# The load stage of a gated cross-attention stack, merged into its first attention

## The chip, the cores and the metric
One core of a Trainium2 chip runs the whole program. The metric is the time of one execution in microseconds (us); the kernel before took 2623.2 us, the median of three runs (2621.74 to 2623.68). TensorE (PE, with PEld for its weight loads), VectorE (DVE), ScalarE (ACT) and GpSimd (POOL) compute; SyncE (SP) issues the transfers here. Engines run their own instruction streams in order and meet at semaphores.

## The reference
The input x has 32 x 64 = 2048 rows of 512 numbers, the context as many. Four layers follow, each a gated cross-attention and a gated feed-forward on a normalized x. Only the first attention is touched:

```
xn  = layernorm(x)
q   = rmsnorm(xn @ Wq.T) * q_norm_w     # 32 heads of 128
k   = rmsnorm(ctx @ Wk.T) * k_norm_w    # 8 heads, each for 4 query heads
v   = ctx @ Wv.T
x   = x + tanh(g_xattn[0]) * softmax(q k' / sqrt(128) + mask) v @ Wo.T
```

Attention runs inside each block of 64 rows. x and the context are needed transposed (features on the partitions), since the products contract over the 512 features.

## The kernel before
All large products are made of bf16 pairs: a float32 number is split into a high part (a bf16 copy, made by ACT or POOL) and a low part (the number minus its high part, made by DVE or POOL), and three matmuls (high-high, high-low, low-high) make one product.

**The load stage** (`load_phase`, L171) brings in x in 4 blocks of 4 tiles (128 rows each, 1 MB a block) and the transposed context in 4 pieces (L191, L193), then the weights of head group 0 (L166, 2.5 MB). For each block of x DVE takes moments (`dve_moments`, L107: statistics L110, aggregation L115, variance L118), POOL raises the variance to the power -1/2 (L99), DVE normalizes four tiles (L126), PE transposes them (L142) through two PSUM banks, ACT makes the high part (L149), DVE the low one (L133). The context's high part is ACT's (L229), its low part half POOL's (L211), half DVE's (L248). A barrier ends the stage.

**The first attention** (`attention0_phase`, L261) then splits the weights of group 0 in ten chunks of 512 columns (ACT L621, DVE L743) and works through 32 items: 8 head groups by 4 row blocks, `per` = 8 items to a pass, 4 passes. The loop (`run`, L328) is a real one over three passes, with the fourth written out behind it. Ahead of it, item (0,0) gets its front: k and v (`project_kv`, L434), q (`project_q`, L450), k transposed (`turn_k`, L460), sums of squares (L472), scores (L486).

**An item's body** holds the back of this item and the front of the next, interleaved by hand on each engine. PE (L529): k and v of the next item; this item's probabilities transposed (`turn_probs`, L495); two q heads; values mixed (L508); the other two q heads; k transposed; values mixed; one output tile (`project_out`, L524); squares and scores; three output tiles. ACT evicts in the same order (`kv_out` L561, `probs_out` L586, `q_out` L574, `heads_out` L593, `keys_out` L597, `exponent` L581). DVE (L715): `softmax_sum` (L656), low parts (L664, L680, L669, L673, L686), `queries_squared` (L706), `softmax_front` (L644 to L651), and `add_out` (L712), which adds output tiles to x and frees their PSUM banks. POOL (L394): `normalize` (L383), `key_factor` (L388), four, three and three chunks of the next group's weights (`split_weights`, L373, L375), `query_factor` (L392). The products pass through a ring of three PSUM banks: a product may start once the third one before it has been freed by DVE.

SP loads the next group's weights into the one staging tile when the group before has been split (L356, L359).

## Time and profile before

| | us |
|---|---|
| median of 3 runs | 2623.2 |
| the profiled execution | 2622.39 |
| its span (first to last instruction) | 2620.6 |
| PE busy (share of the span) | 2305.3 (88%) |
| DVE busy | 1859.2 (71%) |
| ACT busy | 1300.1 (50%) |
| POOL busy | 1093.6 (42%) |

The profile is of one execution. It lists busy time by engine, then groups of instructions by their source line, each with its number, its mean duration and the idle time of its engine ahead of it with what ended it ("<-DVE a_w L743"; "issue" is a wait for nothing that the profile shows). The trace can also be read as a timeline, where a row gives the start, the time from there to the end of the last of its instructions, the engine, line and operation, the tiles (out<-in), their shape, how many instructions are merged, and in brackets the idle time before. Durations of neighbours overlap a little, since an engine starts an instruction before the one before it has fully drained.

### The profile page before, as it was taken

What the parts mean: (1) busy time and instruction counts of PE and PEld (TensorE: products, weight loads), DVE (VectorE), ACT (ScalarE), POOL (GpSimd) and SP (SyncE); (2) the same over time, 40 slices, a digit from 0 to 9 for tenths busy, and PEclk for the clock granted to TensorE, in tenths of its full rate; (3) what the DMA queues carried; (4) which work ended last, traced back from release to release, by engine and by line L of the source; (5) the groups of instructions that cost most, each with busy time, mean ns of one, the idle gap of its engine ahead of it and who ended that gap; (6) DMA issues with size and microseconds to landing.
All of it is one profiled execution on the core that took longest, in us unless ns stands there. A gap on an engine that the chain in (4) does not pass through costs nothing. (4 is left out here: it accounts for less than half of the span.)

```text
span 2620.6 us, 42900 instructions
## 1 busy us (share of the span) xinstructions
PE 2305.3 (88%) x16316; PEld 1260.3 (48%) x16496; DVE 1859.2 (71%) x3032; ACT 1300.1 (50%) x2526; POOL 1093.6 (42%) x900
## 2 busy tenths in 40 slices
PE   2899999999999999778878896758988987899998
PEld 1555555555555555445535453324444444334444
DVE  6576767777676776557757986638888884887765
ACT  3344444444444444344524344646767764556665
POOL 2233333323233321213334442545565554466665
PEclk9999999999999999888979998879999998899999
DMA  4110101010101000110010000010000000210000
GB/s 169 41 41 2 41 2 42 1 41 2 41 2 41 1 33 1 36 48 25 9 63 5 9 1 31 1 39 25 17 20 22 17 13 2 85 61 17 17 17 17
DMA packets 25714, 72.01 MB, mean 27 GB/s; under 512 B 3170, under 2 KB 12002, under 8 KB 23324
## 3 DMA queue, kind: packets, MB, share of 16 engines
q1 hardware_dynamic: 25500, 69.14, 7.4%
q8 instruction: 137, 2.24, 0.4%
q14 instruction: 77, 0.63, 0.1%
HBM read 63.89 MB, written 4.19 MB: 26 GB/s over the span
## 5 line engine op out<-in xcount | busy, mean ns | idle before, releaser
L524 PE MATMUL a_ring<-a_w,a_ot 128*128 128x512 bf16 x1504 | 337.2, 381 | 2.0 <-issue 0.3
L450 PE MATMUL a_ring<-x_high,a_w 128*128 128x512 bf16 x961 | 296.9, 380 | 1.6
L3136 PE MATMUL f_ring<-f_xt,f_wgu 128*128 128x512 bf16 x877 | 229.6, 381 | 3.1 <-DVE f_part L3299 0.6
L3299 DVE SCALAR_TENSOR_TENSOR f_part<-f_ring,f_s_cols,f_part 128x512 f32<-128x512 f32 x224 | 167.9, 749 | 89.5 <-ACT f_part L3209 86.5
L524 PEld LDWEIGHTS a_ring<-a_w,a_ot 128*128 128x128 bf16 x1536 | 146.0, 98 | 175.0 <-issue 9.7
L392 POOL TENSOR_TENSOR a_q_r<-a_q_se,a_minus_half 128x16 f32<-128x16 f32 x32 | 92.8, 2900 | 328.6 <-DVE a_q_se L706 328.6
L3209 ACT ACTIVATE f_part<-f_ring,f_s_cols 128x512 f32<-128x512 f32 x224 | 153.2, 685 | 117.7 <-PE f_ring L3136 117.6
L3073 POOL TENSOR_TENSOR f_part<-f_part 128x512 f32<-128x512 f32 x112 | 159.4, 1424 | 117.8 <-DVE f_part L3299 117.8
L450 PE MATMUL a_ring<-x_low,a_w 128*128 128x512 bf16 x512 | 194.6, 380 | 1.8 <-issue 0.2
L434 PE MATMUL a_ring<-a_w,ctx_high 128*128 128x256 bf16 x1024 | 172.4, 275 | 25.0 <-DVE a_w L743 21.8
L581 ACT ACTIVATE a_sc<-a_sc 128x1024 f32<-128x1024 f32 x32 | 33.8, 1057 | 314.5 <-DVE a_sc L651 314.5
L3149 PE MATMUL f_out<-f_wd,f_h 128*128 128x512 bf16 x657 | 178.3, 379 | 4.4 <-POOL f_h L3078 3.2
L383 POOL TENSOR_TENSOR a_sc<-a_sc,a_rden 128x1024 f32<-128x1024 f32 x32 | 60.8, 1901 | 275.1 <-DVE a_rden L658 275.1
L2581 POOL TENSOR_TENSOR a_qe<-a_qe,a_rqsum 128x1024 f32<-128x1024 f32 x64 | 121.7, 1901 | 126.6 <-DVE a_rqsum L2888 126.6
L450 PEld LDWEIGHTS a_ring<-x_high,a_w 128*128 128x128 bf16 x1024 | 100.3, 98 | 120.6 <-issue 7.6
L669 DVE TENSOR_TENSOR a_q<-a_ring,a_q 128x512 bf16<-128x512 f32 x128 | 88.3, 690 | 85.9 <-ACT a_q L575 85.5
L434 PE MATMUL a_ring<-a_w,ctx_low 128*128 128x256 bf16 x512 | 140.8, 275 | 0.0
L574 ACT ACTIVATE a_q_sq<-a_ring 128x512 f32<-128x512 f32 x128 | 76.4, 597 | 124.9 <-PE a_ring L450 124.9
L3136 PEld LDWEIGHTS f_ring<-f_xt,f_wgu 128*128 128x128 bf16 x896 | 85.6, 98 | 108.4 <-issue 4.7
L2867 DVE TENSOR_REDUCE a_nmax<-a_k 128x2 f32<-128x1024 f32 x64 | 78.3, 1223 | 71.1 <-PE a_k L2628 71.0
L434 PEld LDWEIGHTS a_ring<-a_w,ctx_high 128*128 128x128 bf16 x1024 | 98.5, 99 | 51.7 <-issue 22.6
L2783 ACT ACTIVATE a_qe<-a_qe 128x1024 f32<-128x1024 f32 x64 | 67.7, 1057 | 95.5 <-DVE a_qe L2877 95.5
(378 smaller groups left out, 5490.5 us busy)
## 6 DMA issues: line engine op xcount, KB each, us to landing
staged<-in_w SPq DMA_DIRECT2D x8, 2560.0 KB, 23.1
staged<-in_f_w SPq DMA_DIRECT2D x14, 768.0 KB, 4.0
x_res<-in_x SPq DMA_DIRECT2D x4, 1024.0 KB, 10.1
ctx_f<-in_ctxT SPq DMA_DIRECT2D x4, 1024.0 KB, 14.7
e_c_f<-in_ctx SPq DMA_DIRECT2D x8, 512.0 KB, 3.4
last_rows_f<-in_ctx SPq DMA_DIRECT2D x16, 256.0 KB, 2.9
last_ct<-in_ctxT SPq DMA_DIRECT2D x16, 256.0 KB, 2.7
out_x<-x_res SPq DMA_DIRECT2D x16, 256.0 KB, 2.0
```

The lines of the kernel that those rows point to most:

```text
L392: nc.gpsimd.tensor_tensor(q_r[:], q_se[:], minus_half[:], ALU.pow).then_inc(rq_ready, 1)
L434: last = nc.tensor.matmul(out[:, j * KVCOLS:(j + 1) * KVCOLS], env.ct[a][:, c, t * P:(t + 1) * P], wg[b][:, WKV0 + c * KVCOLS:WKV0 + (c + ...
L450: last = nc.tensor.matmul(out[:], wg[a][:, cols:cols + HD0], env.xt[b][:, c, (k % NS) * W:(k % NS + 1) * W], start=(c == 0 and i == 0), st ...
L524: last = nc.tensor.matmul(out[:], ot[a][:, h, t * P:(t + 1) * P], wg[b][:, WO0 + h * D:WO0 + (h + 1) * D], start=(h == 0 and i == 0), stop ...
L669: nc.vector.tensor_tensor(q[1][:, :, h, :], bank(n, k, QI + h)[:].rearrange("p (b s) -> p b s", s=S), q[0][:, :, h, :], ALU.subtract)\
L2581: nc.gpsimd.tensor_tensor(e, e, rqsum[:, n].unsqueeze(3).broadcast_to([P, 2, H3, HD3]), ALU.mult)\
L2867: nc.vector.tensor_reduce(nmax[:, t % 2, :, m], k_ps[:], AX.X, ALU.max, negate=True)\
L3073: nc.gpsimd.tensor_tensor(part[:, s % 2, i, 0, :], part[:, s % 2, i, 0, :], part[:, s % 2, i, 1, :], ALU.add).then_inc(summed, 1)
L3136: last = nc.tensor.matmul(bank(key)[:], wgu[:, c, i, k * P:(k + 1) * P], xt[p][:, n % 2, k, :], start=(p == 0), stop=(p == 1))
L3149: last = nc.tensor.matmul(out_ps[t][:], h[a][:, s % 3, t * P:(t + 1) * P], wd[b][:, c, :], start=(c == 0 and p == 0), stop=(c == C3 - 1 an ...
L3209: nc.scalar.activation(part[:, s % 2, i, k // 2, :], bank(key)[:], ACT.Copy, scale=s_cols[:, c, i, k:k + 1]).then_inc(act_out, 1)
L3299: nc.vector.scalar_tensor_tensor(acc, bank(key)[:], s_cols[:, s % C3, i, k:k + 1], acc, ALU.mult, ALU.add).then_inc(dve_out, 1)
```

## The change
`StepNorm` and `load_phase` go; everything they did is put into `attention0_phase`, with these differences:

- SP issues pieces in another order: x block 0, context columns of block 0, the k/v part of the first weights, the q part, x block 1, constants, context 1, x 2, context 2, output weights, x 3, and context 3 once context 0 has been split. The context comes by row block, in slices of 512 columns, not by feature chunk.
- The staging places are the second weight pair (`w_split[1]`) and `ot`, which are not used yet; normalized tiles lie in the rest of `w_split[1]` and in `pt`; transposed x goes to the banks of `heads` and `scores` (blocks 0 and 1) or to `k_turned` (blocks 2 and 3).
- Moments are taken for two tiles at a time. Normalizing moves from DVE to ACT (`row`: x times the factor plus a centre, which DVE makes from mean and factor with `centres`).
- The low part of the whole context is POOL's, one block at a time (`ctx_low`). POOL also splits the first output weights, chunk by chunk as in `split_weights` (`split_out_weights`); the other first weights stay ACT's and DVE's (`first_weights`, `first_weights_low`, one 512-column chunk at a time as before).
- Blocks 0 and 1 of x are normalized and transposed ahead of the loop, blocks 2 and 3 inside items (0,0) and (0,1), one tile at a time through the one bank `k_turned`: a tile's transposition waits for the low part of the tile before it.
- The first pass is written out; the loop covers two passes.

- PE's first products wait for the part that they need: k and v of item (0,0) for the two k/v chunks and context 0, q for the four q chunks, items (0,1) to (0,3) for their context block, the first output product for POOL's four chunks.

New helpers left out below: `x_high` and `x_low` are the high and low part of one transposed tile (as L149 and L133), `ctx_high(n)` and `ctx_low(n)` those of one context block (2048 columns; for block 2 in two instructions each), `row_factors(p)` is POOL's power for two tiles, `moments(p)` is `dve_moments` for tiles 2p and 2p+1, `load_x`, `load_ctx`, `load_first` are one transfer each (two for context 2).

```diff
-class StepNorm:
...
-def load_phase(nc, env, d, normalize):
...
+        FRONT = 2 * ST
+        def turned_x(t):
+            return x_bank[t % 4] if t < FRONT else k_turned[:]
+        def normed_x(t):
+            return normed[t % 4] if t < FRONT else normed[t % 2]
+        def late_block(n, k):
+            return k + 2 if isinstance(n, int) and n == 0 and k < 2 else None
...
-            with eng.Fori(0, PASSES0 - 1) as n:
+            for k in range(per):
+                body(0, k, True)
+            with eng.Fori(1, PASSES0 - 1) as n:
...
+            sp.dma_start(gates[:], d["gates"]).then_inc(gates_in, 16)
+            load_x(0)
+            load_ctx(0)
+            load_first(WKV0, WO0, first_kv)
+            load_first(WQ0, WKV0, first_q)
+            load_x(1)
+            sp.dma_start(qkw_in[:], d["qk_norm_w"]).then_inc(const_in, 16)
             sp.dma_start(mask[0:S, :], d["mask"]).then_inc(const_in, 16)
             sp.dma_start(mask[S:P, :], d["mask"]).then_inc(const_in, 16)
-            sp.dma_start(qkw_in[:], d["qk_norm_w"]).then_inc(const_in, 16)
-            sp.wait_ge(first_ready, 10)
+            load_ctx(1)
+            load_x(2)
+            load_ctx(2)
+            load_first(WO0, WALL0, first_o)
+            load_x(3)
+            sp.wait_ge(c_low_done, 1)
+            load_ctx(3)
+            sp.wait_ge(first_ready, 6)
+            sp.wait_ge(out_ready, 4)
             sp.dma_start(w_f[:], d["w0"][1]).then_inc(w_in, 16)
...
+                if late_block(n, k - 1) == 3:
+                    pool.wait_ge(x_turned, NT)
...
                 if front:
                     query_factor(m + 1)
+                if late_block(n, k) == 2:
+                    row_factors(6)
+                    row_factors(7)
+            row_factors(0)
+            row_factors(1)
+            ctx_low(0)
+            row_factors(2)
+            row_factors(3)
+            ctx_low(1)
             key_factor(0)
+            ctx_low(2)
+            split_out_weights(0)
+            split_out_weights(1)
+            row_factors(4)
+            row_factors(5)
             query_factor(0)
+            split_out_weights(2)
+            split_out_weights(3)
+            ctx_low(3)
+            pool.wait_ge(c_low_done, NS)
             run(pool, body)
...
+            def turn_x(t):
+                pe.wait_ge(xn_ready, t + 1)
+                if t >= FRONT:
+                    pe.wait_ge(x_low_done, t)
+                elif t >= 4:
+                    pe.wait_ge(x_low_done, t - 3)
+                for c in range(KC):
+                    last = nc.tensor.transpose(turned_x(t)[:, c * P:(c + 1) * P],
+                                               normed_x(t)[:, c * P:(c + 1) * P], env.ident[:])
+                last.then_inc(x_turned, 1)
             def body(n, k, front):
                 ahead = (n, k + 1) if k < per - 1 else (n + 1, 0)
+                late = late_block(n, k)
                 if front:
                     project_kv(*ahead)
+                if late:
+                    pe.wait_ge(seq_ready, k + 1)
+                    turn_x(late * ST)
                 turn_probs(n, k)
+                if late:
+                    turn_x(late * ST + 1)
                 if front:
                     project_q(*ahead, range(0, 2))
+                if late:
+                    turn_x(late * ST + 2)
                 mix_values(n, k, 0)
+                if late:
+                    turn_x(late * ST + 3)
                 if front:
                     project_q(*ahead, range(2, 4))
+                if late:
+                    pe.wait_ge(x_low_done, late * ST + ST)
                 if front:
                     turn_k(*ahead)
                 mix_values(n, k, 1)
...
                 project_out(n, k, range(1, ST), front)
             pe.wait_ge(const_set, 2)
+            pe.wait_ge(made, 2)
+            for t in range(0, ST):
+                turn_x(t)
             project_kv(0, 0)
+            for t in range(ST, 2 * ST):
+                turn_x(t)
+            pe.wait_ge(first_ready, 6)
             project_q(0, 0, range(H0))
             turn_k(0, 0)
             q_squares(0, 0)
+            pe.wait_ge(x_low_done, FRONT)
             score(0, 0)
             run(pe, body)
...
+            def row(t):
+                act.wait_ge(centre_ready, t // 2 + 1)
+                if t >= FRONT:
+                    act.wait_ge(x_turned, t - 1)
+                elif t >= 4:
+                    act.wait_ge(x_turned, t - 3)
+                nc.scalar.activation(normed_x(t), env.x[:, t, :], ACT.Identity, scale=rstd[:, t:t + 1],
+                                     bias=centre[:, t:t + 1]).then_inc(xn_ready, 1)
...
             def body(n, k, front):
                 ahead = (n, k + 1) if k < per - 1 else (n + 1, 0)
+                late = late_block(n, k)
+                if late:
+                    row(late * ST)
+                    row(late * ST + 1)
                 if front:
                     for h in range(2):
                         kv_out(*ahead, h)
+                if late:
+                    x_high(late * ST)
                 probs_out(n, k)
+                if late:
+                    row(late * ST + 2)
+                    x_high(late * ST + 1)
+                    row(late * ST + 3)
                 if front:
                     for h in range(2):
                         q_out(*ahead, h)
+                if late:
+                    x_high(late * ST + 2)
                 heads_out(n, k, 0)
+                if late:
+                    x_high(late * ST + 3)
                 if front:
                     for h in range(2, 4):
                         q_out(*ahead, h)
...
                 if front:
                     exponent(*ahead)
...
+            act.wait_ge(gates_in, 16)
+            nc.scalar.activation(env.tg[:], gates[:], ACT.Tanh).then_inc(tanh_done, 1)
+            ctx_high(0)
+            first_weights((4, 5), first_kv)
+            for t in range(0, ST):
+                row(t)
+            for t in range(0, ST):
+                x_high(t)
+            first_weights(range(0, 4), first_q)
+            ctx_high(1)
+            for t in range(ST, 2 * ST):
+                row(t)
             act.wait_ge(qkw_ready, 1)
             for h in range(2):
                 kv_out(0, 0, h)
-            for h in range(H0):
-                q_out(0, 0, h)
+            for t in range(ST, 2 * ST):
+                x_high(t)
+            q_out(0, 0, 0)
+            q_out(0, 0, 1)
+            ctx_high(2)
+            q_out(0, 0, 2)
+            q_out(0, 0, 3)
             keys_out(0, 0)
+            ctx_high(3)
             exponent(0, 0)
+            act.wait_ge(c_low_done, 3)
             run(act, body)
...
             def body(n, k, front):
                 ahead = (n, k + 1) if k < per - 1 else (n + 1, 0)
+                late = late_block(n, k)
                 softmax_sum(n, k)
                 if front:
                     for h in range(2):
                         kv_low(*ahead, h)
                     keys_squared(*ahead)
+                if late:
+                    x_low(late * ST)
                 probs_low(n, k)
+                if late:
+                    x_low(late * ST + 1)
                 if front:
                     keys_scaled(*ahead)
                     for h in range(2):
                         q_low(*ahead, h)
+                if late:
+                    x_low(late * ST + 2)
                 heads_low(n, k, 0)
+                if late:
+                    x_low(late * ST + 3)
                 if front:
                     for h in range(2, 4):
                         q_low(*ahead, h)
...
                 if front:
                     queries_squared(*ahead)
                     softmax_front(*ahead)
+                if late == 2:
+                    moments(6)
+                    moments(7)
                 add_out(n, k, range(1, ST))
...
+                if late == 2:
+                    centres(6)
+                    centres(7)
+            moments(0)
+            moments(1)
+            centres(0)
+            centres(1)
+            first_weights_low((4, 5), 0)
+            moments(2)
+            moments(3)
+            for t in range(0, ST):
+                x_low(t)
+            first_weights_low(range(0, 4), 2)
+            centres(2)
+            centres(3)
+            dve.wait_ge(const_in, 48)
+            nc.vector.tensor_scalar(qkw[:], qkw_in[:, 0:1], qkw_in[:, 1:2], float(np.sqrt(HD0)),
+                                    ALU.mult, ALU.mult).then_inc(qkw_ready, 1)
             for h in range(2):
                 kv_low(0, 0, h)
             keys_squared(0, 0)
+            for t in range(ST, 2 * ST):
+                x_low(t)
             keys_scaled(0, 0)
             for h in range(H0):
                 q_low(0, 0, h)
             keys_low(0, 0)
+            moments(4)
+            moments(5)
             queries_squared(0, 0)
             softmax_front(0, 0)
+            centres(4)
+            centres(5)
+            dve.wait_ge(tanh_done, 1)
             run(dve, body)
...
```

## Rows read from the trace of the kernel before
**Rows 1.** Busy time by stretch of one loop item: us, PE, PEld, DVE, ACT, POOL.
```profile
124.00:155.50 31.50, 31.26 (x259) 18.41 (x260) 23.04 (x33) 13.76 (x32) 11.54 (x10) 1.00 0.01 2
```
**Rows 2.** Timeline of the load stage.
```profile
6.99 2.47 DVE L110 BATCH_NORM_STATS2 a_norm_stats<-x_res 128x6 f32<-128x512 f32 x4 [6.99 <-DMA x_res<-in_x]
...
10.24 1.03 POOL L99 TENSOR_TENSOR a_norm_rstd<-a_norm_var_eps,a_norm_minus_half 128x4 f32<-128x4 f32 x1 [8.71 <-DVE a_norm_var_eps L118]
...
16.33 1.28 DVE L133 TENSOR_TENSOR x_low<-a_norm_turned,x_high 128x512 bf16<-128x512 f32 x2
...
37.75 1.90 ACT L229 ACTIVATE ctx_high<-ctx_f 128x2048 bf16<-128x2048 f32 x1
...
49.34 4.06 POOL L211 TENSOR_TENSOR ctx_low<-ctx_f,ctx_high 128x2048 bf16<-128x2048 f32 x1 [5.48 <-ACT ctx_high L229]
51.09 6.66 DVE L248 TENSOR_TENSOR ctx_low<-ctx_f,ctx_high 128x2048 bf16<-128x2048 f32 x2 [2.90 <-ACT ctx_high L229]
```
**Rows 3.** DMA rate in 40 slices of 3 us from the span's start.
```profile
GB/s 54 304 377 398 416 418 421 453 421 410 3 0 0 0 0 0 0 0 0 0 11 0 0 294 422 164 0 3 0 0 5 0 0 0 0 0 0 5 0 0
```
**Rows 4.** Timeline from the stage boundary to the first transposed keys.
```profile
59.54 4.77 ACT L621 ACTIVATE a_w<-staged 128x512 bf16<-128x512 f32 x9
...
62.34 6.10 DVE L743 TENSOR_TENSOR a_w<-staged,a_w 128x512 bf16<-128x512 f32 x10
...
68.58 0.58 PE L434 MATMUL a_ring<-a_w,ctx_high 128*128 128x256 bf16 x2 [21.75 <-DVE a_w L743]
...
86.62 0.60 PE L460 MATMUL a_k_turned<-ident,a_k_n 128*128 128x128 f32 x4
```
**Rows 5.** Timelines of POOL, DVE, ACT and PE around the first item's softmax.
```profile
91.35 2.90 POOL L392 TENSOR_TENSOR a_q_r<-a_q_se,a_minus_half 128x16 f32<-128x16 f32 x1 [12.02 <-DVE a_q_se L706]
101.99 1.90 POOL L383 TENSOR_TENSOR a_sc<-a_sc,a_rden 128x1024 f32<-128x1024 f32 x1 [7.74 <-DVE a_rden L658]
...
104.96 0.61 POOL L373 CAST a_w<-staged 128x512 bf16<-128x512 f32 x1
105.65 1.16 POOL L375 TENSOR_TENSOR a_w<-staged,a_w 128x512 bf16<-128x512 f32 x1
...
94.29 1.23 DVE L644 TENSOR_TENSOR a_sc<-a_scores,a_q_r 128x1024 f32<-128x1024 f32 x1 [3.02 <-POOL a_q_r L392]
...
99.32 1.06 ACT L581 ACTIVATE a_sc<-a_sc 128x1024 f32<-128x1024 f32 x1 [10.17 <-DVE a_sc L651]
...
101.30 0.40 ACT L561 ACTIVATE a_k_f<-a_ring 128x256 f32<-128x256 f32 x1
...
103.95 1.63 PE L495 MATMUL a_scores<-ident,a_sc 128*128 128x128 f32 x8 [4.78 <-POOL a_sc L383]
```
**Rows 6.** Timeline of PE: the same step (L495) of later items.
```profile
137.11 1.04 PE L495 MATMUL a_scores<-ident,a_sc 128*128 128x128 f32 x8
...
168.54 1.04 PE L495 MATMUL a_scores<-ident,a_sc 128*128 128x128 f32 x8
...
358.54 1.09 PE L495 MATMUL a_scores<-ident,a_sc 128*128 128x128 f32 x8 [0.61 <-POOL a_sc L383]
...
863.44 1.04 PE L495 MATMUL a_scores<-ident,a_sc 128*128 128x128 f32 x8
894.79 1.04 PE L495 MATMUL a_scores<-ident,a_sc 128*128 128x128 f32 x8
```
**Rows 7.** DVE's timeline at item (0,0)'s end, and at the loop's jump.
```profile
131.06 2.06 DVE L712 SCALAR_TENSOR_TENSOR x_res<-a_ring,tanh_gates,x_res 128x512 f32<-128x512 f32 x3
...
354.99 1.22 DVE L656 TENSOR_REDUCE a_den<-a_sc 128x16 f32<-128x1024 f32 x1 [1.89 <-issue]
```
**Rows 8.** Later lines: count, duration ns min/median/max, first and last start.
```profile
L1150 ACT ACTIVATE e_tiles<-x_res,e_shift,e_rstd x16: 797/807/814, 1108.5 to 1281.8; 128x512 f32<-128x512 f32 x16
...
L935 POOL TENSOR_TENSOR e_rstd<-e_var_eps,e_minus_half x8: 695/700/702, 1107.5 to 1279.2; 128x2 f32<-128x2 f32 x8
```
**Rows 9.** Page, DMA queues: packets, MB, share of 16 engines.
```profile
q8 instruction: 137, 2.24, 0.4%
```

More of the change, by code:

```diff
@@ L365, in _ @@
         def _(pool):
+            nc.gpsimd.memset(env.ident[:], 0.0).then_inc(zeroed, 1)
+            nc.gpsimd.memset(env.ones[:], 1.0).then_inc(made, 1)
+            pool.wait_ge(zeroed, 1)
+            nc.gpsimd.affine_select(out=env.ident[:], in_=env.ident[:], compare_op=ALU.not_equal, fill=1.0, base=0,
+                                    pattern=[[-1, P]], channel_multiplier=1).then_inc(made, 1)
             nc.gpsimd.memset(minus_half[:], -0.5).then_inc(const_set, 1)
@@ L421, in project_kv @@
                 if first:
-                    pe.wait_ge(first_ready, 10)
-                elif k % NS == 0:
+                    pe.wait_ge(first_ready, 2)
+                if isinstance(n, int) and n == 0 and k < NS:
+                    pe.wait_ge(c_low_done, k + 1)
+                if not first and k % NS == 0:
                     pe.wait_ge(w_ready, 2 * n + k // NS)
@@ L713, in add_out, with moments, centres, x_low @@
                                                    ALU.mult, ALU.add).then_inc(free, 1)
+            def moments(p):
+                dve.wait_ge(x_in[p // 2], 16)
+                if p >= 2:
+                    dve.wait_ge(mv_done, p - 1)
+                for t in (2 * p, 2 * p + 1):
+                    last = nc.vector.bn_stats(stats[:, t % 4, :], env.x[:, t, :])
+                last.then_inc(stats_done, 1)
+                dve.wait_ge(stats_done, p + 1)
+                nc.vector.memset(pace[:], 0.0)
+                for t in (2 * p, 2 * p + 1):
+                    last = nc.vector.bn_aggr(mv[:, t, :], stats[:, t % 4, :])
+                last.then_inc(mv_done, 1)
+                dve.wait_ge(mv_done, p + 1)
+                nc.vector.tensor_scalar(var_eps[:, 2 * p:2 * p + 2], mv[:, 2 * p:2 * p + 2, 1], EPS, None, ALU.add)\
+                    .then_inc(var_ready, 1)
+            def centres(p):
+                dve.wait_ge(rstd_ready, p + 1)
+                nc.vector.scalar_tensor_tensor(centre[:, 2 * p:2 * p + 2], mv[:, 2 * p:2 * p + 2, 0], -1.0,
+                                               rstd[:, 2 * p:2 * p + 2], ALU.mult, ALU.mult).then_inc(centre_ready, 1)
+            def x_low(t):
+                dve.wait_ge(x_high_done, t + 1)
+                nc.vector.tensor_tensor(env.xt[1][:, :, t * P:(t + 1) * P],
+                                        turned_x(t).rearrange("p (c q) -> p c q", c=KC),
+                                        env.xt[0][:, :, t * P:(t + 1) * P], ALU.subtract).then_inc(x_low_done, 1)
+            def first_weights_low(chunks, done):
+                for i, c in enumerate(chunks):
+                    cols = slice(c * CHUNK0, (c + 1) * CHUNK0)
+                    dve.wait_ge(first_high, done + i + 1)
+                    nc.vector.tensor_tensor(w_split[0][1][:, cols], w_f[:, cols], w_split[0][0][:, cols], ALU.subtract)\
+                        .then_inc(first_ready, 1)
             def body(n, k, front):
                 ahead = (n, k + 1) if k < per - 1 else (n + 1, 0)
+                late = late_block(n, k)
                 softmax_sum(n, k)
@@ L3391, in build @@
         with ExitStack() as outer:
-            env.staged = Staged(nc, outer, d, [p for p in ("a0", "a1", "a2", "f2", "a3") if p in phases])
+            env.staged = Staged(nc, outer, d, [p for p in ("a1", "a2", "f2", "a3") if p in phases])
             quant = QuantStart(nc, outer, env, d)
@@ L3397, in build @@
                 env.ct = env.cth, env.ctl = high, low
[L3398 to L3405 removed]
+                with nc.sbuf_tensor("x_high", [P, KC, T], BF16) as high, \
+                        nc.sbuf_tensor("x_low", [P, KC, T], BF16) as low:
+                    env.xt = high, low
+                    attention0_phase(nc, env, d)
                 if "a1" in phases:
```

240 lines of the change are left out of this document (69 added, 171 removed).

## The prediction

> **What bounds the kernel now.** I read the busy time by stretch first. In a loop item PE is busy 31.3 of 31.5 us, DVE 23, ACT 14, POOL 12 [rows 1]: PE is the bound, the others have slack in sum. The timeline gives the beat: the probabilities of item (0,1) are turned at 137.11, those of the next item at 168.54, so 31.43 us an item in the loop; in the written-out last pass 863.44 and 894.79 give 31.35 [rows 6]. Ahead of the loop it is otherwise. The first projection starts at 68.58, after 21.75 us of PE idleness, and item (0,0)'s probabilities are turned at 103.95 [rows 4, 5], though the transfers, running at about 0.41 MB/us, had all landed by about 30 us [rows 3]. So the first 104 us are a chain of DVE, ACT and POOL, and the change cuts there. I use the first turning of probabilities (before: 103.95) as the mark: how much earlier is it, and what do the items behind it pay?
>
> **Ahead of the mark.** The durations are those of [rows 2, 4, 5, 8]; positions are us from the span's start.
>
> *Transfers.* x block 0 comes first, as before: 6.99 [rows 2]. At 0.41 MB/us a megabyte takes 2.55 us, so context 0 lands at 9.5, the k/v weights at 10.8, the q weights at 13.4, x 1 at 15.9, context 1 at 18.5, the rest by 33, ahead of every use (x 2 is wanted at 49, context 3 at 47). SP's waits for context 0 and for the weights hold up only transfers that come well before their use: group 1's weights are issued at about 61 and take 6.5 us; POOL wants them at 70.
>
> *Is SBUF shared?* DVE's two subtractions of 2048 columns took 6.66 us from 51.09 while a POOL subtraction ran from 49.34 to 53.40 [rows 2]. From 53.40 to 57.75 is 4.35 us, 2.17 each: the first one simply waited. So I let a DVE operation with two SBUF operands wait for the POOL one that runs. That speaks against this change, which hands all four 4.06 us subtractions of the context to POOL. The Trainium skill, GPSIMD Engine Reference, section Specifications, says so too: the two engines share SBUF interfaces, with contention for DVE instructions with two SBUF inputs. The page gives no duration; by its rule the mark would be where I put it, without it as in rival A.
>
> *To block 1.* Four tiles of moments took 3.25 us to the power's start [rows 2], two take 1.75. ACT: context 0's high part 9.5 to 11.4 (1.90), k/v chunks to 12.5 (0.53 each), four rows at 0.8 to 15.6 (L1150 is such an operation [rows 8]). POOL: context 0's low part 11.5 to 15.6. DVE: the two k/v low chunks wait for that, then 0.61 each: 16.9. PE turns four tiles by 17.3 and projects k, v to about 24; nobody waits for that. DVE goes on: moments of block 1, 3.5 us, to 20.4; four low parts of x at 0.64 [rows 2] to 22.9. ACT has meanwhile done x high, the q chunks (20.1) and context 1 (22.0), so POOL subtracts context 1 from 22.1 to 26.2, and DVE's four q chunks wait for it: 26.2 to 28.7. Centres: 29.0.
>
> *To the queries.* ACT: rows of block 1 to 32.0, two k/v evictions (101.30 minus 100.28, 1.1 each [rows 5]) to 34.2, four x high parts to 36.3. PE: turnings behind the rows, then q from 33.0, 12 matmuls a head at 0.216 (kv and q took 18.0 us before, some 5 of them at half clock [rows 4]), so heads end at 35.7, 38.8, 41.4, 44.4 with a little for the ring. ACT evicts a head in three passes, 1.75: 38.0, 40.6; context 2 in two halves, 42.6; then 44.4, 46.2. DVE follows: keys' low part at 48.8.
>
> *POOL's queue.* Context 2's low part 42.7 to 47.4, with DVE's turns between; two output chunks at 1.8 (0.61 and 1.16 [rows 5]) to 51.1; factors of block 2 at 0.70 [rows 8] behind DVE's moments(4), (5) (48.8 to 52.35), so 53.15. Only then `query_factor`, 2.90: 56.1. Before, it could start 0.2 us after its input.
>
> *To the mark.* `softmax_front` is four passes in 5.0 us (94.29 to 99.32). Two of them have two SBUF operands, and POOL now has two more output chunks (3.7) and context 3 (4.1) behind the factor: the last pass ends between 62.2 and 66.3, as DVE gets its turn before or after context 3. Exponent 1.1, sum and reciprocal 1.5, `normalize` 1.9 and not before context 3 is done: the mark falls at 68.3 to 70.9. I take 69.5, **34.5 us earlier**. Bounds: 60 if nothing on DVE ever waits for POOL; 76 if the q projection runs at half clock (5 us) and POOL's small factors also queue behind long operations.
>
> **Behind the mark.**
> - Item (0,0). Four tiles are turned through one bank. Four transposes are 0.60 on PE [rows 4]. The first tile lies in PE's wait for the probabilities. Each next one waits for ACT's (0.6) and DVE's (0.69) part of the one before. Say q heads 0, 1 end at A. Tile 3 is turned and values mixed by A+1.4, but ACT evicts q head 1 first (to A+1.85), then the tile (A+2.45), DVE subtracts by A+3.2: PE stands 1.8 and goes on at A+3.85 instead of A+0.83, +3.0. Tile 2 costs 0.6 and a wait of 0.7. Sum **+4.3**.
> - `moments(6)`, `moments(7)` stand on DVE ahead of the three `add_out`. Those start at 131.06, as soon as the softmax front is through, and the next item's k/v projection waits for the first: its bank comes free at 131.8, just when PE arrives, so there is no cover [rows 7]. The two moments are 3.5 us, the centres 0.3 ahead of the next sum: **+3.6**.
> - Item (0,1): tile 1 now lies in PE's full beat. 0.6, a wait of 1.0 ahead of tile 2, 0.6, and again 3.0: **+5.2**.
> Bounds for the three: 8 if all waits are covered, 20 if each tile's round is bare.
> - The loop. Written-out items are 0.08 us shorter: eight, 0.6. One jump becomes a plain entry. DVE stood 1.89 us at a jump [rows 7], of which 1.4 reached PE (358.54 is 254.6 behind 103.95, that is 33.16, seven beats of 31.43 and 1.4); one more jump and the loop's end together cost 2.0 up to 863.44, so an end costs 0.6, and I take an entry at that: 0.8. **-1.4**. Bounds: 0 and -2.
> - At no cost: PE's waits for context 1 to 3 and for the output weights (all done by 66, used after 54, 98 or later; only the output weights, ready at 61, come near, and their product starts at about 83). POOL's wait for the last turning is met an item earlier. The 16.4 us of context work are off the mark's chain except as counted. SBUF places are dead ones.
>
> **Sum.** -34.5 + 4.3 + 3.6 + 5.2 - 1.4 = -22.8. The profiled execution took 2622.4 (1.8 more than its span), so 2599.6; the median lies 0.8 above it: **2600.4**.
>
> **Rivals.**
> - A: POOL hardly delays DVE. Then moments of block 1 start at 15.9, the q chunks don't wait (-4.3), the query factor ends at 50.4, context 3 at 58.2, the mark falls at 60.1: -43.8 + 11.7, about 2591. For it: only long POOL operations are seen to hold DVE. Against: the 6.66 us.
> - B: the new queues cost more. The mark at 76 and the items 16 instead of 13: -28 + 16 - 1 = -13, about 2610. For it: ACT and DVE serve two chains in a fixed order, and PE's idleness drops its clock; the first turning after 4.78 us idle took 1.63 instead of 1.04 [rows 5, 6].
> - C, slower: code. All code comes by DMA, 2.24 MB in 137 packets of 16 KB [rows 9], and the first pass is now written out. DVE's 1.89 us at the jump [rows 7] show what a fetch not made in time costs. An item with 259 matmuls and 260 weight loads [rows 1] is two or three such packets for PE alone: some 19 for eight items, bare 36 us, so 2600.4 + 36 = 2636. It decides from 23 us of bare fetches on. Against: the written-out last pass is faster, not slower [rows 6]. The Trainium skill, Runtime: NRT & Kernel Launch, section Instruction fetch mechanics, has the same: straight code is fetched ahead, a taken branch stalls.
> - D: no gain. The merged stage turns out as serial as the two, through POOL's queue: 32 us of work with waits for ACT. It would need the mark at 92: 2623.
>
> **Chances.** My forecast (2594 to 2606) 0.5, A 0.2, B 0.2, C 0.04, D 0.06. The range leaves out C, D and the outer edges of A and B: 2587 to 2614. What can be told from no change is about 0.2%, 5.2 us. Faster by more: 0.91; within: 0.05; slower: 0.04.
>
> **What would show it.** The first L495-like turning near 69.5; PE idle before it for some 8 us, put down to POOL's `normalize`; the query factor ending near 56; DVE's q chunks ending 2 to 3 us after POOL's context 1. Items: 41 us from the mark to the second turning of probabilities (33.2 before), 37 to the third, then 31.4. PE waiting 1 to 2 us for `x_low` some three times, and 3.5 us for `add_out` once. Wrong if the mark lies past 80, if later items lose their beat, or if PE shows idle "issue" in the first pass.

## The result, and the profile after

The changed kernel took 2600.73 us (median of 4 runs, 2599.61 to 2608.64) against 2623.44 (4 runs, 2621.74 to 2626.01): ratio 0.9919, 95% interval 0.9898 to 0.994. A second series of five gave 2605.20 (2601.28 to 2608.74) against 2625.12, ratio 0.992 (0.9907 to 0.9934). So it is about 20 us faster, with more scatter than before. The profiled execution is one of the long ones, 2608.64 with a span of 2606.9.

PE's timeline of the first items, changed kernel (`turn_probs` is now L425, `turn_x` L468, `project_kv` L364):

```profile
65.65 1.09 PE L468 MATMUL a_k_turned<-ident,a_w 128*128 128x128 f32 x4 [7.63 <-issue]
68.24 1.97 PE L425 MATMUL a_scores<-ident,a_sc 128*128 128x128 f32 x8 [1.50 <-POOL a_sc L291]
...
81.12 1.08 PE L468 MATMUL a_k_turned<-ident,a_w 128*128 128x128 f32 x4 [2.06 <-DVE x_low L753]
105.85 0.59 PE L364 MATMUL a_ring<-a_w,ctx_high 128*128 128x256 bf16 x2 [3.42 <-DVE x_res L727]
...
114.40 1.04 PE L425 MATMUL a_scores<-ident,a_sc 128*128 128x128 f32 x8
...
150.72 1.04 PE L425 MATMUL a_scores<-ident,a_sc 128*128 128x128 f32 x8
...
182.15 1.04 PE L425 MATMUL a_scores<-ident,a_sc 128*128 128x128 f32 x8
...
1063.92 1.85 PE L425 MATMUL a_scores<-ident,a_sc 128*128 128x128 f32 x8 [4.68 <-POOL a_sc L291]
```

The mark is at 68.24 (103.95 in [rows 5]), item (0,0) lasts 46.16 us to the next turning (33.16 in [rows 6]), item (0,1) 36.32 (31.43), then the beat is back (31.43 from 150.72 to 182.15). The last turning stands at 1063.92; in the kernel before it is this row:

```profile
1082.41 1.97 PE L495 MATMUL a_scores<-ident,a_sc 128*128 128x128 f32 x8 [4.68 <-POOL a_sc L383]
```

Of 35.7 us won at the mark 18.5 are left there.

The first row above is one that the prediction had named as a sign against it: PE idle for "issue" in the first pass, 7.63 us. It is probably not late code. PE turns the first late tile there, and ACT normalizes that tile in the first of these two instructions, released by DVE's centres:

```profile
64.74 1.52 ACT L573 ACTIVATE a_w<-x_res,a_centre,a_rstd 128x512 f32<-128x512 f32 x2 [2.93 <-DVE a_centre L748]
```

PE starts 0.91 us after ACT does. In ctx3, mom45 and all2 (below) ACT starts this row at 60.94, 58.48 and 55.49, and PE its own 0.90 later each time. So PE follows ACT, and the 7.63 us end with the centres; the profile itself doesn't name that release.

DVE and POOL ahead of the mark:

```profile
12.40 4.75 DVE L761 TENSOR_TENSOR a_w<-staged,a_w 128x512 bf16<-128x512 f32 x2 [0.72 <-ACT a_w L565]
...
22.82 5.57 DVE L761 TENSOR_TENSOR a_w<-staged,a_w 128x512 bf16<-128x512 f32 x4
...
36.45 0.87 DVE L711 TENSOR_SCALAR a_k_n<-a_k_f,a_k_r 128x128 f32<-128x128 f32 x4
...
40.20 0.69 DVE L688 TENSOR_TENSOR a_q_sq<-a_q_sq 128x512 bf16<-128x512 f32 x1
...
44.75 0.68 DVE L684 TENSOR_TENSOR a_q<-a_ring,a_q 128x512 bf16<-128x512 f32 x1
45.39 1.98 DVE L688 TENSOR_TENSOR a_q_sq<-a_q_sq 128x512 bf16<-128x512 f32 x1
...
56.35 1.59 DVE L661 TENSOR_TENSOR a_sc<-a_sc,a_mask 128x1024 f32<-128x1024 f32 x1
...
60.64 4.08 DVE L748 SCALAR_TENSOR_TENSOR a_centre<-a_mv,a_rstd 128x2 f32<-128x2 f32 x2
64.65 1.21 DVE L671 TENSOR_REDUCE a_den<-a_sc 128x16 f32<-128x1024 f32 x1
```

```profile
11.92 4.08 POOL L267 TENSOR_TENSOR ctx_low<-a_w,ctx_high 128x2048 bf16<-128x2048 f32 x1 [0.44 <-ACT ctx_high L585]
...
21.96 4.07 POOL L267 TENSOR_TENSOR ctx_low<-a_w,ctx_high 128x2048 bf16<-128x2048 f32 x1 [0.67 <-ACT ctx_high L585]
...
42.14 4.67 POOL L267 TENSOR_TENSOR ctx_low<-a_ot,ctx_high 128x1024 bf16<-128x1024 f32 x2 [6.99 <-ACT ctx_high L585]
...
52.15 2.90 POOL L300 TENSOR_TENSOR a_q_r<-a_q_se,a_minus_half 128x16 f32<-128x16 f32 x1
...
55.01 0.61 POOL L273 CAST a_w<-staged 128x512 bf16<-128x512 f32 x1
...
56.80 1.61 POOL L273 CAST a_w<-staged 128x512 bf16<-128x512 f32 x1
...
59.60 5.04 POOL L267 TENSOR_TENSOR ctx_low<-a_w,ctx_high 128x2048 bf16<-128x2048 f32 x1
```

Laid side by side the rows are one story: each DVE row with two SBUF operands that meets a POOL subtraction of the context is stretched to that one's end. Two chunks take 4.75 us instead of 1.3 (to 17.1, POOL ends at 16.0), four take 5.57 instead of 2.5 (POOL ends at 26.03). Even the two small centres, 128x2, take 4.08 (POOL ends at 64.64), and the softmax sum behind them starts at 64.65. Beside context 2 (42.14 to 46.81) the low part of a q head, with one operand in PSUM (`a_ring`), takes its usual 0.68, and the low part of the squares right behind it, with both operands in SBUF, 1.98 instead of 0.69.

Busy time of PE, PEld, DVE, ACT and POOL by stretch in item (0,0); the sixth figure behind the comma is the granted clock as a share of 2.4 GHz:

```profile
68.20:73.00 4.80, 4.76 (x18) 3.32 (x19) 3.50 (x7) 3.75 (x7) 3.76 (x5) 0.50 0.00 0
73.00:82.00 9.00, 6.95 (x40) 3.77 (x39) 7.01 (x11) 4.89 (x9) 4.15 (x5) 0.88 0.00 0
82.00:90.00 8.00, 8.00 (x43) 3.74 (x42) 2.50 (x5) 3.68 (x7) 0.00 (x0) 0.85 0.01 2
90.00:106.00 16.00, 12.58 (x129) 6.76 (x128) 12.73 (x25) 2.96 (x5) 4.30 (x3) 0.97 0.01 2
106.00:114.40 8.40, 8.40 (x53) 6.51 (x52) 2.96 (x7) 2.93 (x9) 1.90 (x1) 0.66 0.00 0
```

The clock drops from 2.4 to 1.2 GHz three times: ahead of the mark, around the 2.06 us wait at 81, and after the 3.42 us wait at 105.85, where the k/v projection takes 8.1 us (105.85 to 113.96) instead of 5.2. One minus the clock, times the stretch, gives 2.4 + 1.1 + 1.2 + 2.9 = 7.6 us, without the fourth row, whose drop lies in PE's own wait (102.42 to 105.85, clock 0.87) and costs nothing; in the kernel before, item (0,0) lost 1.7 this way (33.16 us at 0.95).

### The profile page after: what moved, and what is told of

Its sections match the earlier page's. It is cut to its first block and busy times, and to the rows that moved or that the text cites. A ratio compares the mean times of both kernels' runs of the same rounds, so it can differ in the third digit from the quotient of the medians.

```text
span 2606.9 us, 42675 instructions
## 1 busy us (share of the span) xinstructions
PE 2328.9 (89%) x16496; PEld 1264.7 (49%) x16496; DVE 1853.8 (71%) x3026; ACT 1309.3 (50%) x2539; POOL 1113.3 (43%) x914
## 5 line engine op out<-in xcount | busy, mean ns | idle before, releaser
L456 PE MATMUL a_ring<-a_w,a_ot 128*128 128x512 bf16 x1536 | 343.9, 381 | 0.0
L380 PE MATMUL a_ring<-x_high,a_w 128*128 128x512 bf16 x1024 | 317.4, 382 | 0.0
L364 PE MATMUL a_ring<-a_w,ctx_high 128*128 128x256 bf16 x1024 | 174.7, 278 | 6.4 <-DVE x_res L727 5.5
L364 PE MATMUL a_ring<-a_w,ctx_low 128*128 128x256 bf16 x512 | 141.8, 277 | 0.0
L364 PEld LDWEIGHTS a_ring<-a_w,ctx_high 128*128 128x128 bf16 x1024 | 99.3, 99 | 33.5 <-DVE x_res L727 14.8
```

What stands on the lines that cost most here:

```text
L364: last = nc.tensor.matmul(out[:, j * KVCOLS:(j + 1) * KVCOLS], env.ct[a][:, c, t * P:(t + 1) * P], wg[b][:, WKV0 + c * KVCOLS:WKV0 + (c + ...
L380: last = nc.tensor.matmul(out[:], wg[a][:, cols:cols + HD0], env.xt[b][:, c, (k % NS) * W:(k % NS + 1) * W], start=(c == 0 and i == 0), st ...
L456: last = nc.tensor.matmul(out[:], ot[a][:, h, t * P:(t + 1) * P], wg[b][:, WO0 + h * D:WO0 + (h + 1) * D], start=(h == 0 and i == 0), stop ...
```

## The experiments

The marks of each profiled execution, in us, with the median of its runs; the kernel before ran beside them at 2625.1 (beside the changed kernel's second series, moments, port and unroll), 2624.3 (handoff to all) and 2622.6 (shift to noctx3). Ratios to it: unroll 0.9995 (0.9986 to 1.0004), moments 0.9903 (0.9888 to 0.9919), port 0.9901 (0.9886 to 0.9916), handoff 0.9898 (0.9883 to 0.9913), ctx3 0.9914 (0.9901 to 0.9928), mom45 0.9913 (0.99 to 0.9927), all 0.9871 (0.9856 to 0.9887), noctx3 0.9871 (0.9856 to 0.9886), shift 0.993 (0.9917 to 0.9944). Runs of different groups are best compared by these ratios.

| kernel | mark | item (0,0) | item (0,1) | last turning | median |
|---|---|---|---|---|---|
| changed | 68.24 | 46.16 | 36.32 | 1063.92 | 2600.7, 2605.2 |
| moments | 68.92 | 37.06 | 36.32 | 1055.17 | 2599.2 |
| port | 65.41 | 41.65 | 36.33 | 1056.13 | 2599.3 |
| unroll | 104.48 | 33.08 | 31.35 | 1081.63 | 2623.5 |
| handoff | 67.70 | 42.15 | 34.32 | 1056.91 | 2597.7 |
| ctx3 | 64.67 | 42.96 | 36.33 | 1056.83 | 2600.9 |
| mom45 | 65.24 | 43.03 | 36.31 | 1057.45 | 2601.1 |
| all | 59.19 | 41.47 | 34.32 | 1048.08 | 2590.9 |
| shift | 70.87 | 41.44 | 36.32 | 1061.47 | 2603.3 |
| all2 | 59.23 | 36.98 | 34.32 | 1043.17 | 2584.6 |
| noctx3 | 62.16 | 37.01 | 34.30 | 1046.21 | 2588.4 |

The mark itself varies a little. POOL's query factor ahead of it starts at 52.15 in the changed kernel, and at 52.84, 51.62 and 51.38 in moments, handoff and ctx3, whose edits all lie behind it. So 0.8 us of a shift of the mark can be chance.

**The changed kernel again.**

> The changed kernel, unaltered, in a second profiled execution. Theory 1: its profiled execution of 2608.6 us against 2599.6 to 2601.2 in the others is chance outside the first attention; then most of the 8 us lie behind the last turning of probabilities (1543.0 us from it to the end, against 1538.2 in the kernel before), the median is 2600 to 2601, and the marks (68.24, 114.40, 150.72, last 1063.92) return within 0.5. Theory 2: the 8 us are in item (0,0), whose 46.16 us hold 2.8 us of half-clock k/v projection and a half-clock turning; then the item is 3 us or more shorter in an execution near 2600.

2608.74 profiled, the marks 68.31, 114.51, 150.84 and 1063.90: the same execution to 0.1 us, item (0,0) at 46.20, and 1543.1 us from the last turning to the end. The median was 2605.2, not 2600 to 2601, so that the first median was at the low end. The 4.8 us lost behind the last turning are then no chance of one execution; but neither theory is excluded, since both profiled executions are long ones and the short ones left no trace.

**Unroll.** The kernel before with its first pass written out:

```diff
-            with eng.Fori(0, PASSES0 - 1) as n:
+            for k in range(per):
+                body(0, k, True)
+            with eng.Fori(1, PASSES0 - 1) as n:
```

> The kernel before, with its first pass written out and nothing else changed. The loop's term of the forecast says -1.4 us (eight beats 0.08 shorter, one jump made an entry). The trace of the changed kernel says about -0.7. The rival of slow code fetch says +23 to +36, with PE idle on issue in the first pass; a mark (first turning of probabilities) later than 103.95 by over 1 us would also speak for it.

Ratio 0.9995 (0.9986 to 1.0004). The last turning is 0.78 us earlier, no PE wait in the first pass is put down to issue, and written-out items take 31.35 to 31.42. Rival C (code fetch) is refuted. The mark came 0.53 us later, though nothing ahead of it was edited; from the mark to the last turning the run is 1.31 us shorter, 0.86 of it in the one interval where a jump became an entry (32.01 instead of 32.87). So the loop's term, 1.4, is about right.

**Moments.** `moments(6)`, `moments(7)` from ahead of `add_out` to behind the fourth late `x_low`; the centres stay ahead of `add_out`, and the factors go ahead of `query_factor`:

```diff
                 if late:
                     x_low(late * ST + 3)
+                if late == 2:
+                    moments(6)
+                    moments(7)
...
                 if late == 2:
-                    moments(6)
-                    moments(7)
-                add_out(n, k, range(1, ST))
-                if late == 2:
                     centres(6)
                     centres(7)
+                add_out(n, k, range(1, ST))
```

> The changed kernel with the moments of tiles 12 to 15 taken in a DVE gap of item (0,0) (behind x_low of the fourth late tile, where DVE stood 3.56 us) instead of ahead of the three add_out. Theory 1 (a stall costs its length and the clock that it loses): the 3.42 us wait for add_out and the 2.8 us of half-clock projection behind it both go, item (0,0) is about 40 us instead of 46.16, and the run about 6 us shorter. Theory 2 (the stall costs its length alone): 3.4 us shorter, the projection stays at 8.1 us. Theory 3 (the softmax chain binds as well): under 1 us, with PE waiting for POOL's normalize instead.

PE's timeline of this run:

```profile
100.30 0.38 PE L364 MATMUL a_ring<-a_w,ctx_high 128*128 128x256 bf16 x2 [0.20 <-DVE x_res L727]
...
105.98 1.04 PE L425 MATMUL a_scores<-ident,a_sc 128*128 128x128 f32 x8
```

The wait shrinks from 3.42 to 0.20 and the projection behind it from 8.1 to 5.2: theory 1, the stall costs its length and the clock. But the clock's part isn't fixed: behind the same wait of 3.4 us the projection took 8.1 us in handoff too, and 6.5 to 6.8 in port, ctx3, mom45 and shift, so 1.3 to 2.9 us on top of the wait. The item is 9.1 us shorter, 3.0 more than these two, because the half-clock stretch at 82 to 90 was missing too, though no edit touched it. That pointed to the clock's own chance, tested by shift. Against the changed kernel the run gained 1.5 or 6.0 by its two series, of which the second, 6.0, ran beside it; at the last turning, 8.75.

**Port.** POOL waits until DVE's q chunks are split:

```diff
             row_factors(3)
+            pool.wait_ge(first_ready, 6)
             ctx_low(1)
```

> The changed kernel with POOL's subtraction of context 1 held back until DVE has split the four q chunks. Theory 1 (a DVE operation with two SBUF operands waits for the POOL one that runs): the four chunks take 2.5 us instead of 5.57 from 22.82, the centres of block 1 come 3.0 us earlier, and the mark falls 2 to 3 us before 68.24. Theory 2 (the 5.57 us have another cause, the high parts or semaphores): the chunks take as long, the mark stays within 0.3 us. If POOL's own queue sets the mark instead, the centres move by 3.0 and the mark by under 1.

DVE's timeline:

```profile
22.76 2.49 DVE L762 TENSOR_TENSOR a_w<-staged,a_w 128x512 bf16<-128x512 f32 x4
25.16 0.22 DVE L749 SCALAR_TENSOR_TENSOR a_centre<-a_mv,a_rstd 128x2 f32<-128x2 f32 x2
```

5.57 has become 2.49 by keeping POOL away and by nothing else, the centres come 3.15 us earlier, the mark 2.83. Theory 1 as expected: the interference lies on the mark's chain and passes through nearly whole.

**Handoff.** The third late tile is turned between q heads 0 and 1 on PE, ACT and DVE alike:

```diff
-                    project_q(*ahead, range(0, 2))
-                if late:
-                    turn_x(late * ST + 2)
+                    project_q(*ahead, range(0, 1))
+                    turn_x(late * ST + 2)
+                    project_q(*ahead, range(1, 2))
```

> The changed kernel with the third late tile of items (0,0) and (0,1) turned between the q heads 0 and 1 instead of behind head 1, and its ACT and DVE parts behind those of head 0. Theory 1 (ACT serves the q head before the tile, and PE waits for the tile's round): PE's two waits of 2.06 us for x_low vanish, item (0,1) is 34.3 instead of 36.3 us, item (0,0) 2 us shorter or more where the lost clock comes back too; the run 4 to 5 us shorter. Theory 2 (the single PSUM bank itself is the limit, wherever the tile stands): the wait moves to head 1 or to the fourth tile and the items stay within 0.5 us.

Both waits of 2.06 are gone, and item (0,1) takes 34.32, 2.00 less (34.30 to 34.32 in every run with this edit). So the order in which ACT serves head and tile cost it, not the single bank. The 1.26 us wait for the second tile, which the edit leaves, stays. 2597.7 (2597.2 to 2597.9) lies below both series of the changed kernel.

**Ctx3.** `ctx_low(3)` from ahead of the loop to item (0,0), behind `key_factor`:

```diff
                     key_factor(m + 1)
+                if late_block(n, k) == 2:
+                    ctx_low(3)
+                    pool.wait_ge(c_low_done, NS)
...
             split_out_weights(3)
-            ctx_low(3)
-            pool.wait_ge(c_low_done, NS)
             run(pool, body)
```

> The changed kernel with POOL's subtraction of context 3 moved from ahead of the loop into item (0,0), behind normalize and key_factor. Theory 1 (context 3 holds DVE's two small centres for 4 us and with them the first softmax sum, and POOL's normalize behind it): the sum starts right behind the exponent, the centres take 0.2 us instead of 4.08, the mark falls 2 to 3 us before 68.24. Theory 2 (tiny DVE operations aren't held; the sum waited for something else): the mark stays within 0.5. In item (0,0) DVE's keys_scaled and q_sq parts would then wait for context 3 instead, without PE noticing.

DVE's timeline:

```profile
59.86 0.22 DVE L749 SCALAR_TENSOR_TENSOR a_centre<-a_mv,a_rstd 128x2 f32<-128x2 f32 x2
61.13 1.22 DVE L672 TENSOR_REDUCE a_den<-a_sc 128x16 f32<-128x1024 f32 x1 [1.05 <-ACT a_sc L544]
...
69.10 4.74 DVE L712 TENSOR_SCALAR a_k_n<-a_k_f,a_k_r 128x128 f32<-128x128 f32 x4
```

The centres take 0.22, the sum follows the exponent, the mark comes 3.57 earlier, a little more than expected; 0.77 of that is there already at the query factor, which the edit doesn't touch. The last clause was wrong: `keys_scaled` (4.74 us for four, 0.87 undisturbed) was held by the moved subtraction, and PE's wait for a tile grew from 2.06 to 2.44. The run, 2600.9, lies between the two series of the changed kernel and shows no gain of its own.

**Mom45.** `moments(4)`, `moments(5)` behind the q chunks, their factors behind context 1, `query_factor` behind the first output chunk. On DVE `moments(4)`, `moments(5)` go from behind `keys_low(0, 0)` to behind the q chunks, `centres(4)`, `centres(5)` from behind `softmax_front(0, 0)` to ahead of `keys_scaled(0, 0)`, and on POOL:

```diff
             ctx_low(1)
+            row_factors(4)
+            row_factors(5)
             key_factor(0)
...
             split_out_weights(0)
-            split_out_weights(1)
-            row_factors(4)
-            row_factors(5)
             query_factor(0)
+            split_out_weights(1)
             split_out_weights(2)
```

> The changed kernel with the moments of tiles 8 to 11 taken in DVE's gap behind the q chunks (3.85 us idle at 28.65), their factors right behind context 1 on POOL, and query_factor right behind the first output chunk. Theory 1 (the query factor waits for DVE's moments and for POOL's queue): it starts 2.5 to 3 us before 52.15, the mark falls 2 to 3 us before 68.24. Theory 2 (what is behind it on POOL, three output chunks and context 3, sets the mark, since normalize stands behind them): the factor comes earlier, the mark moves by under 1 us.

The factor started at 48.92 and the mark came at 65.24, both 3 us earlier, as theory 1 says. But the edit also takes the centres out from ahead of the softmax sum, and the run doesn't separate the two: `normalize` now started right behind context 3 (63.29), where before it had waited 1.65 us more for the sum, and only the other 1.4 us of the mark's gain are POOL's queue ending earlier. PE waited 5.07 us for `normalize`: POOL's queue is the next bound, which is theory 2's point.

**All.** The edits of moments, port, handoff, ctx3 and mom45 together, each as shown above.

> The five edits together (moments 6 and 7 in the gap, context 1 behind the q chunks, the third late tile between the heads, context 3 inside item (0,0), moments 4 and 5 early). If each gains what it gains alone and none covers another, the mark falls near 60 to 62, item (0,0) takes about 35 us, item (0,1) 34.3, and the run is 14 to 18 us shorter than the changed kernel's 2600 to 2605, about 2587. Rival: with the mark that early PE's k/v projection of item (0,1), or the next chain, covers part of it, and 3 us or more are missing.

The mark reached 59.19. Item (0,0) took 41.47 instead of 35, and 3.9 us of the run's gain are missing (2590.9 instead of 2587), as in the rival, though by a wait that it didn't name. PE and POOL tell why:

```profile
73.43 0.89 PE L470 MATMUL a_k_turned<-ident,a_w 128*128 128x128 f32 x4 [4.29 <-DVE x_low L757]
```

```profile
65.05 1.01 POOL L296 TENSOR_TENSOR a_k_r<-a_k_se,a_minus_half 128x4 f32<-128x4 f32 x1 [5.92 <-DMA staged<-in_w]
```

POOL waits for group 1's weights ahead of `key_factor`, which needs none of them. In the changed kernel they had landed by then; in ctx3 and mom45 the same wait was already there, with 3.15 and 2.92 us.

**All2.** That wait moved behind `key_factor` and context 3, in item (0,0) alone:

```diff
-                if k % NS == 0 and more:
+                first = late_block(n, k) == 2
+                if k % NS == 0 and more and not first:
                     pool.wait_ge(w_in, 16 * g)
...
-                if late_block(n, k) == 2:
+                if first:
                     ctx_low(3)
                     pool.wait_ge(c_low_done, NS)
+                    pool.wait_ge(w_in, 16 * g)
```

> The five edits together, and POOL's wait for group 1's weights in item (0,0) moved behind key_factor and context 3. Theory 1 (in the run of the five edits POOL stood 5.92 us for the weights ahead of key_factor, and context 3 then held DVE's keys_scaled, so PE waited 4.29 us for a tile): the mark stays at 59.2, key_factor ends near 60.6, PE's 4.29 us wait goes, item (0,0) is 36 to 38 us instead of 41.5, the run 3.5 to 5 us shorter than 2590.9. Theory 2 (context 3 in item (0,0) holds DVE wherever it starts): the wait stays above 2 us.

`key_factor` at 59.73, the 4.29 us wait gone, the item at 36.98, the median 2584.59 (2584.39 to 2585.96): ratio 0.9857 (0.9842 to 0.9873), the fastest kernel of the study. Theory 1 as expected; the gain was 6.3 by the medians, but the kernel before was 1.7 us shorter too beside this run, and at the last turning the gain is 4.9.

**Noctx3.** The kernel all without the edit of ctx3: `ctx_low(3)` is again ahead of the loop, behind `split_out_weights(3)`.

> The five edits without moving context 3. Theory 1: POOL is busy to 60.2 before normalize, the mark is 62.1 instead of 59.2, but DVE isn't held in item (0,0); item (0,0) is then 3 to 4 us shorter than the 41.5 of the five edits unless POOL's wait for group 1's weights (landed at 65) still holds key_factor to 66 and keys_scaled to 67, in which case PE waits 1 to 2 us for a tile. The run within 1.5 us of 2590.9.

Mark 62.16 as expected, item (0,0) 37.01, so 4.5 shorter than with all five, somewhat more than expected. `key_factor` did wait for the weights (2.92 us, to 65.03), but PE waited for no tile. It waited here, in noctx3 and then in all2:

```profile
82.75 0.94 PE L403 MATMUL a_k_turned<-a_ones,a_q_sq 128*128 128x1 bf16 x32 [0.77 <-DVE a_kt L719]
```

```profile
79.79 0.94 PE L406 MATMUL a_k_turned<-a_ones,a_q_sq 128*128 128x1 bf16 x32 [0.96 <-DVE a_kt L722]
```

All2 has the same wait with its weights' wait out of the way, and in both runs DVE is busy without a gap from the moved moments up to these keys. So it is probably the gap chosen for the moments, which is no longer free once PE runs ahead; no run shows it alone. The median, 2588.4, is 2.5 below all, but the kernel before was 1.7 lower beside it, and the ratios are the same, 0.9871; so by the ratio it is within 1.5.

**Shift.** Three idle statistics on DVE, nothing else:

```diff
+            dve.wait_ge(x_in[0], 16)
+            for i in range(3):
+                nc.vector.bn_stats(spare[:, i, :], env.x[:, 0, :])
             moments(0)
```

> The changed kernel with three idle statistics (1.9 us) on DVE ahead of the first moments; no other work differs. By the durations alone everything from there shifts by 1.6 to 1.9 us: mark near 70, item (0,0) again 46.2, and the run 1.8 us longer. Theory 1 (item (0,0)'s 46.2 us against 41 to 43 in the variants is TensorE's clock: where it falls depends on when PE's pauses lie, not on their length): item (0,0) comes out at another length, 41 to 44, with the 2.06 and 3.42 us waits unchanged, and the run may even be shorter than the changed kernel's. Theory 2 (the variants' edits are what shortened it): 46.2 again.

PE's timeline:

```profile
70.87 1.97 PE L426 MATMUL a_scores<-ident,a_sc 128*128 128x128 f32 x8 [1.50 <-POOL a_sc L292]
...
82.28 0.63 PE L469 MATMUL a_k_turned<-ident,a_w 128*128 128x128 f32 x4 [2.06 <-DVE x_low L754]
105.36 0.59 PE L365 MATMUL a_ring<-a_w,ctx_high 128*128 128x256 bf16 x2 [3.41 <-DVE x_res L728]
...
112.31 1.04 PE L426 MATMUL a_scores<-ident,a_sc 128*128 128x128 f32 x8
```

The waits are the same, 2.06 and 3.41; the item is 4.7 us shorter. The transposes behind the first wait ran at 2.4 GHz (0.63 for four; 1.08 before). With 1.9 us more work the last turning came 2.45 us earlier than in the changed kernel; the median, 2603.3, lies between its two series, so that a shorter run isn't shown. Theory 1: part of item (0,0)'s length is where the clock happens to fall. The mark moved by 2.63 and not by 1.6 to 1.9, since the second centre now met POOL's context 0 and took 4.01 us. The rest of the handed-out gains is to be read with this: mark and waits tell what an edit does, item (0,0)'s length and the median only within some 4 us.

## Why the prediction was right

The time (2600.4 forecast, 2600.73 and 2605.20 measured) and the direction were right, but the near match of the first median is partly luck: of the nine executions in the two series two, 2608.64 and 2608.74, lie above the stated range, and just these are the ones with a trace. By the profiled execution, 9.1 us above the span forecast (2597.8), the terms were:

- **The mark**, forecast 69.5 (68.3 to 70.9), came at 68.24. The shared-SBUF waits, which carried it, are shown by port and ctx3. The Trainium skill, GPSIMD Engine Reference, section Specifications, names DVE instructions with two SBUF inputs; the rows agree, down to 128x2. The query factor ended at 55.05 instead of 56.1, mostly because DVE was through with the keys' low part at 48.0 instead of 48.8. One detail failed: I had not seen that the centres of block 2 stand ahead of the softmax sum and would be held; `normalize` was charged to POOL's queue instead (it starts at 66.28, 1.6 behind context 3). So the sign "some 8 us, put down to `normalize`" came as 7.63 us ahead of the first late tile and only 1.50 for `normalize`. Off by -1.3.
- **The hand-offs.** The waits were 2.06 and 1.26 where I had 1.8 and 1.0; item (0,1) took 36.32 (36.6 forecast). Right there; in item (0,0) the wait ahead of the second tile, priced at 0.7, didn't occur, since that tile could be turned right behind the probabilities (at 70.00).
- **moments(6), (7)**: the wait was 3.42 (3.5 to 3.6). Right as a wait.
- **Item (0,0) in sum** was 46.16, not 41.1. This is the step that failed: "+4.3" and "+3.6" priced the pauses by their length and left out TensorE's clock, which fell in them. Of the 5.1 us missing 2.9 lie in the projection behind `add_out` (moments), the rest, less what the kernel before lost too, in the q heads and transposes. I had the clock in rival B only as a remark on the first turning.
- **The loop**, -1.4, was -0.7 (913.20 instead of 913.87 from the third to the last turning); unroll, which has this term alone, gave -1.3 from its mark on.
- **Behind the attention**, taken at nothing: 1543.0 us instead of 1538.2. Not all of this need be the merge's: unroll, with the code of the kernel before, took 1540.1, and the nine variants of the changed kernel 1539.2 to 1542.7. The work is the same; here is one row of it in the kernel before, and the same instructions in the changed one:

```profile
1615.33 1.29 PE L2304 MATMUL f_t<-ident,f_h 128*128 128x128 f32 x8 [1.81 <-ACT f_h L2353]
```

```profile
1595.71 1.97 PE L2385 MATMUL f_t<-ident,f_h 128*128 128x128 f32 x8 [1.47 <-ACT f_h L2434]
```

And the first 49 us of the last stage, before and after, at a clock of 0.90 and 0.83:

```profile
2231.00:2280.00 49.00, 41.83 (x158) 14.63 (x160) 42.18 (x63) 24.67 (x40) 23.30 (x21) 0.90 0.26 89
```

```profile
2214.50:2263.50 49.00, 42.54 (x148) 14.10 (x149) 39.41 (x60) 22.87 (x37) 21.39 (x20) 0.83 0.24 81
```

Together -1.3 + 5.1 - 0.3 + 0.7 + 4.8 = 9.0. That the loss behind the attention is the clock is argued from such rows, and from shift, which shows the same in item (0,0); no run isolates it, and the mean clock of the whole stretch reads 0.93 in both. Why single executions of one program differ by up to 9 us stays open.

Rival A is refuted by the stretched rows, C by unroll (the one "issue" wait of the changed kernel follows ACT), D by the mark. B's mechanism, idleness that costs clock, was the true part of it, in the items rather than at the mark.

## What to carry to other kernels

Merging a stage into the next pays by the wait of the bounding engine that it removes; then every operation put into the beat costs its round trip, its place in each in-order queue, and the clock that PE loses in the pause. Put moved work in a gap of its engine that the timeline shows, ahead of nothing that another engine waits for, and keep GpSimd's long operations away from DVE's two-operand ones on the path: here the five edits and the moved wait, which include both rules, gave another 16 us (ratio 0.9857 instead of 0.9919). When a gain is collected, look at what was just in time before, such as the weights that POOL waited for.

## What the runs showed of the hardware

Two DVE operations of 128x2 with two SBUF operands took 4.08 us beside a GpSimd subtraction, and 0.22 without (ctx3). One of 128x512 with an operand in PSUM took its usual 0.68. It works both ways: GpSimd's casts took 1.61 us instead of 0.61 beside DVE's softmax passes, context 3 5.04 instead of 4.07. In ctx3 four float32 TENSOR_SCALAR operations of 128x128, SBUF to SBUF, were held as well: 4.74 us instead of 0.87.

TensorE's clock after a pause depends on when the pause falls: the same 2.06 us wait was followed by transposes at 1.2 GHz (1.08 us) in the changed kernel and at 2.4 GHz (0.63) with 1.9 us of idle work put ahead. A part of a kernel can thus get shorter by a delay: 4.7 us in one item. And the same wait of 3.4 us was followed by a projection of 8.1 us in two kernels and of 6.5 to 6.8 in four, against 5.2 without a wait.
